# When x tiles 3 and 4 are asked for, against the pieces of the value weights

### What is the reference?

```python
def _L0_attn_ref(x, W):            # called with the layer norm of x
    kv = x @ W.T
    K, V = (kv[..., :d], kv[..., d:])
    scores = jnp.einsum('bqd,bkd->bqk', x, K) + mask     # causal
    attn = jax.nn.softmax(scores, axis=-1)
    return x + jnp.einsum('bqk,bkd->bqd', attn, V)

def _L0_ffn_ref(x, rail_maker, rail_up_proj, w_cproj):
    xr = x.reshape(b, t, RAILS, RAIL_W)
    y = jnp.einsum('btri,hrij->bthrj', xr, rail_maker)
    z = jnp.einsum('bthrj,hrkj->bthrk', y, rail_up_proj)
    h = jax.nn.gelu(z.reshape(b, t, -1), approximate=False)
    return h @ w_cproj.T

x = x + _L0_attn_ref(_layernorm(x), L0_attn_W)
x = x + _L0_ffn_ref(_layernorm(x), rail_maker, rail_up_proj, w_cproj)
```

### Which lines change?

SyncE no longer asks for x tile 3 at once, but when the first left piece of the value weights has landed. It asks for x tile 4 when the fifth left piece has landed, and no longer the fourth.

```diff
     def sync_program(e):
         for q in range(NT):
+            if q == 3:
+                e.wait_ge(d_wva[0], 16)
             if q == 4:
-                e.wait_ge(d_wva[3], 16)
+                e.wait_ge(d_wva[4], 16)
             if q == 5:
                 e.wait_ge(d_wva[7], 16)
             if q == 6:
```

### What did one profiled run look like?

The page is one execution under the profiler, slowest core; times in us unless marked ns, Lnnn a source line. Parts: engine busy times, 40 slices in busy tenths (PEclk is TensorE's granted clock), DMA queues, the critical chain, the costliest instruction groups (busy, mean ns, idle before and its releaser), DMA issues.

```text
span 1087.4 us, 17862 instructions; the slowest of 8 cores (1085.4 to 1087.4 us)
## 1 busy us (share of the span) xinstructions
PE 1077.1 (99%) x5444; PEld 473.6 (44%) x5444; DVE 790.3 (73%) x1256; ACT 454.4 (42%) x536; POOL 465.3 (43%) x528
## 2 busy tenths in 40 slices
PE   8999999999999999999999999999999999999998
PEld 5444444444444444444444444444444444444443
DVE  4840365549778887878777878787887778887786
ACT  3634322133444444444444444444444444444442
POOL 5350122247626161626263534344353626162654
PEclk9999999999999999999999999999999999999999
DMA  9794043575250505050413233141505050505034
GB/s 184 224 122 73 13 60 67 88 114 96 41 78 2 78 1 79 1 78 5 75 18 61 33 46 46 33 57 23 76 3 78 1 78 1 79 1 78 1 136 174
DMA packets 71480, 68.00 MB, mean 63 GB/s; under 512 B 44512, under 2 KB 48608, under 8 KB 71136
## 3 DMA queue, kind: packets, MB, share of 16 engines
q0 software_dynamic: 23328, 39.86, 25.1%
q1 hardware_dynamic: 47776, 26.48, 10.1%
q10 hardware_dynamic: 288, 0.52, 0.1%
HBM read 88.08 MB, written 8.39 MB: 89 GB/s over the span
## 4 chain that ended last, share of the span: by engine, by line
PE 96%; DMA 2%; POOL 1%; DVE 1%; issue 0%; ACT 0%; DVEq 0%; ACTq 0%; SPq 0%; POOLq 0%
PE PS L615 72%; PE PS L583 5%; PE PS L554 5%; PE PS L530 5%; PE PS L607 4%; PE PS L517 3%; DMA wv_bf<-wvT 2%; DMA x_t<-x 1%; POOL wv_bf L246 0%; PE PS L537 0%; PE PS L569 0%; PE PS L504 0%; POOL wv_bf L249 0%; DVE vt L848 0%; DVE bnst L829 0%
## 5 line engine op out<-in xcount | busy, mean ns | idle before, releaser
L788 DVE TENSOR_TENSOR x_t<-PS,x_t 128x512 f32<-128x512 f32 x640 | 438.7, 686 | 165.5 <-PE PS L615 163.2
L997 ACT ACTIVATE h<-PS 128x2048 bf16<-128x2048 f32 x128 | 240.3, 1877 | 194.9 <-PE PS L607 194.9
L615 PE MATMUL PS<-T,h 128*128 128x512 bf16 x1024 | 263.5, 380 | 0.0
L351 POOL TENSOR_TENSOR T<-wlo 128x512 bf16<-128x512 bf16 x64 | 71.9, 1151 | 295.7 <-DVE S L822 295.7
L351 POOL TENSOR_TENSOR T<-whi,T 128x512 bf16<-128x512 bf16 x124 | 143.8, 1190 | 57.7 <-DVE S L822 55.5
L969 ACT COPY x_t<-PS 128x512 f32<-128x512 f32 x128 | 74.6, 583 | 184.5 <-PE PS L615 184.5
L615 PEld LDWEIGHTS PS<-T,h 128*128 128x128 bf16 x1024 | 95.1, 98 | 120.2 <-issue 14.0
L615 PE MATMUL PS<-whi,h 128*128 128x512 bf16 x512 | 132.1, 380 | 0.0
L615 PE MATMUL PS<-whi,S 128*128 128x512 bf16 x512 | 131.3, 379 | 0.2
L615 PE MATMUL PS<-wlo,S 128*128 128x512 bf16 x512 | 131.4, 379 | 0.0
L615 PE MATMUL PS<-wlo,h 128*128 128x512 bf16 x512 | 131.4, 379 | 0.0
(11 more groups left out here) (91 smaller groups left out, 932.5 us busy)
## 6 DMA issues: line engine op xcount, KB each, us to landing
wlo<-wcT POOLq DMA_DIRECT2D x64, 256.0 KB, 7.5
whi<-wcT POOLq DMA_DIRECT2D x64, 256.0 KB, 12.2
x_t<-x SPq DMA_DIRECT2D x16, 512.0 KB, 8.3
y<-x_t SPq DMA_DIRECT2D x30, 256.0 KB, 2.3
wv_bf<-wvT POOLq DMA_DIRECT2D x16, 128.0 KB, 14.9
wk_bf<-wkT POOLq DMA_DIRECT2D x16, 128.0 KB, 4.9
abA<-abp POOLq DMA_DIRECT2D x1, 1024.0 KB, 11.6
abB<-abp POOLq DMA_DIRECT2D x1, 1024.0 KB, 16.8
```

The source lines that it names most:

```text
L351: i = e.tensor_tensor(out=out[:, z, :], in0=a[:, z, :], in1=b[:, z, :], op=ALU.subtract)
L615: i = e.matmul(bank(bk), A[:, z, j * 128:(j + 1) * 128], B[:, z, :], start=(first and z == 0), stop=(z == 3), skip_group_check=True)
L788: e.tensor_tensor(out=acc, in0=bank(bk), in1=acc, op=ALU.add).then_inc(v_cpe, 1)
L997: e.activation(out=h[Bk % 2][:, R % 2, :, :, :].rearrange("p z s t -> p z (s t)"), in_=bank(bk, 4).rearrange("p (z k) -> p z k", k=512), f ...
```

### How fast was the old version?

| | before |
|---|---|
| time, median of 3 runs | 1089.7 us (1089.55 to 1090.02) |
| the profiled execution's own time | 1088.92 us |
| its span on the slowest core, core 0 | 1087.4 us |
| spans of the other seven cores | 1085.4 to 1086.8 us |
| granted TensorE clock, all cores | 0.999 to 1.000 |
| TensorE (PE) busy | 1077.1 us, 99% |
| VectorE (DVE) busy | 790.3 us, 73% |
| TensorE's share of the chain that ended last | 96% |
| DMA's share of that chain | 3% (value weights 2%, x tiles 1%) |

### What happened to the run time?

New time over old: 1.0035, so close to no change.

The change made the kernel slower. It took 1093.39 us in the median of 8 runs against 1089.62 us for the kernel before; the ratio is 1.0035 with a 95% interval of 1.0026 to 1.0045, so 2.8 to 4.9 us more.

A forecast was written before the change was run, and what follows sets the result against it. The prediction took TensorE to bound the kernel. A 1.8 us delay less 0.6 and 0.3 us of lost waits gave +0.9 us, about +0.7 us after smaller waits: 1090.4 us, range 1088.7 to 1092.4 us.

The forecast's parts named there:

- TensorE bounds the kernel: Whole kernel: TensorE is the limiting engine, busy 1077.1 of 1087.4 us.
- the weights cost it 2.3 us of waiting: First 40 us: TensorE waits 2.3 us for weights in three places, the most that earlier pieces can give back.
- tile 3 is asked for at 10.7 us: Start of kernel: first left piece, issued at 1.7 us, lands 9.0 us later, and tile 3 is requested then.
- tile 3 takes 6.5 us to land: Tile 3's load beside only the weight queue: 6.5 us, so it is in at about 17.2 us.
- The delay of tile 3's transposes: TensorE's transposes, before at 19.41 us, start 1.8 us late as the normalized tile moves to 21.2 us.
- the sum: First 40 us: 1.8 - 0.6 - 0.3 = +0.9 us, about +0.7 us after smaller weight waits vanish.
- VectorE's order overlaps the same delay: Tile 2's copy-out, in order behind tile 3's statistics, is late too, but within the same delay.
- a late TensorE loses its later waits: Waits of 0.62 us at 28.29 us (right piece) and 0.29 us at 40.94 us (tile 7) disappear.
- the later pieces come about when they did: Later weight pieces and tiles keep their landing times, as the two queues carry the same bytes.
- the best case: Pieces gain enough to cover tile 3's lateness, most of 2.3 us returns; slowest core falls to 1088.2 us.
- tile 4's later request adds nothing: x tile 4, asked for one piece later, should add nothing to the forecast loss.
- if tile 3 took 9 us: Slower-landing case for tile 3, 9 us instead of 6.5 us: the end would be 1092.9 us.

### Why was the prediction wrong?

The main cause of the loss: x tile 3, asked for behind the first weight piece, landed at 19.7 us in place of 13.7 us on core 0, and at 19.3 us on core 4, the slowest after. TensorE, which works in order, had nothing to do in the meantime. With only this half of the change the span of the slowest of cores 0 to 3 was 1091.6 us against 1087.35 us before, the whole loss; with only the other half, tile 4 behind the fifth piece, 1087.55 us. Issue to landing on core 0 in the kernel before, of tile 3 (asked for at 2.4 us) and of tiles 4 and 5 (asked for at 16.5 and 20.5 us, beside the weight queue):

```profile
DMA to landing us min/median/max: 11.3/11.3/11.3
DMA to landing us min/median/max: 9.1/9.1/9.1
DMA to landing us min/median/max: 7.8/7.8/7.8
```

- That TensorE bounds the kernel was right, and so was that the weights cost it 2.3 us of waiting on core 0 (3.5 us on core 2, the most of any). After the change those waits are gone.
- That tile 3 is asked for at 10.7 us was right: it was 10.8 us on core 0 and 10.6 us on core 4.
- That tile 3 takes 6.5 us to land "with only the weight queue beside it" was the first step that failed. It took 8.7 us on core 4, and 7.9 to 9.4 us over the eight cores. With the other weight pieces held back until the tile was in, it took 3.3 to 4.1 us, so the weight queue is what slows it. No row gave the 6.5 us. The trace before already had the nearest cases, tiles 4 and 5 on core 0, which took 9.1 and 7.8 us. An x tile in that company costs about 8 to 9 us, and the spread over all 16 tiles, which the estimate leaned on, mixes tiles with the weights beside them and tiles without.
- The delay of tile 3's transposes was put at 1.8 us by the sum, and was 4.8 us on core 0 (19.41 to 24.23 us) and 4.4 us from slowest core to slowest core (19.41 to 23.77 us). 2.1 us of the latter difference is the landing, at 19.3 us in place of 17.2. The rest is what stands between: the statistics began at 19.35 us and the transposes at 23.77 us, a little behind the normalized tile at 23.36 us, as the value matmuls ahead of them were running at half rate.
- The clock was the second step that failed: it was no term of the sum. The granted clock fell to 0.50 on all eight cores: on five of them while TensorE stood still, on cores 5 and 6 as it came back (21.28 and 21.52 us), and on core 2 at about 21.3 us, after it had come back at 20.46 us. With 80 identity products filling the wait the clock stayed at 1.00 and the span of the slowest of cores 0 to 3 was 1090.6 us, 0.9 us less than in the changed kernel. The Trainium skill, "TensorE: Matmul & The Clock Gate", section "Part 1: The HAM clock gate", has an idle TensorE fall back to half its clock; the windows agree, with 1.00 at the wait's start and 0.50 during or soon after it.
- That VectorE's order overlaps the same delay was right. Most of TensorE's wait is put down to the copy-out of tile 2, behind the statistics of tile 3, but with the two swapped the wait moved to the normalized tile 3 and the span of the slowest of cores 0 to 3 was 1092.9 us, 1.4 us more than in the changed kernel. The row named the engine that came last, not what had to be mended.
- That a late TensorE loses its later waits was right in kind: the 0.62 us for a right weight piece and the 0.29 us for tile 7 are gone on core 0. But the half clock took about as much back. From tile 3's transposes to tile 4's it was 10.5 us in the mean of cores 0 to 3 before, with the waits, and 10.5 us after, at half rate in part; with the wait filled it was 9.29 us.
- That the later pieces come about when they did was right for the last of the left pieces (19.6 us in place of 20.4 on core 0), but the second to the fifth landed 2.9 to 3.9 us sooner there. So the gain from which the best case started was real, and TensorE could not use it: its next work needed the copy-out of tile 2, which stands behind the statistics of the late tile 3.
- That tile 4's later request adds nothing was right within 0.2 us.

The prediction said 1092.9 us if tile 3 took 9 us. It took 8.7, which gives 1092.6 us by the same sum; with about 1.0 us for the clock on top it is 1093.6 us, close to the measured 1093.39 us. That the two agree so well is in part luck, as the waits and the clock differ by core. Slower by over 0.2%, which came true, was given 0.15.

One thing was hidden by the choice of core. On core 0, the slowest before, tile 3's transposes started at 19.41 us; on core 4 they started at 17.80 us. Core 4, not core 0, ended up slowest in the profiled execution: it lost 5.97 us at these transposes and 6.4 us in its span (1085.6 to 1092.0 us), where core 0 lost 3.3 us (1087.4 to 1090.7 us).

### What carries over to other kernels?

Before a load is put behind another one, take its time to land from loads of the same trace that ran beside the same queue, not from the spread of all of them, and follow its consumers to the bounding engine: here 3.3 to 4.1 us alone were 7.9 to 9.4 us in company. When the bounding engine is given a wait of several microseconds where it had none, add a term for the clock after it, or keep it busy through the wait. And work the sum on more cores than the slowest, as another core may be the one that the change makes last. An earlier weight gains nothing where the next instruction in order waits for something else.

### What did the runs show of the hardware that was not expected?

The half-rate stretch is not a fixed price. In the changed kernel it cost about 1 us in the slowest core's time, and from 0.4 us (9.7 against 9.29 us) to 1.9 us (11.17 against 9.29 us) by core between tile 3's transposes and tile 4's. The cores that paid most, 1, 3 and 4, still read 0.50 in the window from 24 to 26 us, where the others read 0.70 to 0.82. With tile 2's copy-out, and so its values, moved ahead of the wait, TensorE stood still for 6.2 us at a stretch on core 1, the clock was still 0.51 in the window from 28 to 30 us, and the slowest of cores 0 to 3 took 1.4 us more than in the changed kernel. The 0.5 MB of tile 3 moved in 8.7 us while the weight queue held 90.7% of the DMA engines' time and moved only 1.05 MB with it (counted in the bf16 that is written; it is read as twice that in float32): the bytes written say little of how two queues share the engines.
